# Two additions of the gated values on GpSimd, and a new order of the work on every engine

**Profiler page.** One profiled execution on the slowest core, in us unless ns is written; L12 is line 12 of the kernel. 1 busy time (PEld: TensorE's weight loads), 2 busy tenths in 40 slices (PEclk: granted clock), 3 DMA queues, 4 the chain that ended last, 5 costly groups with the idle time before them and its releaser, 6 DMA issues.

```text
span 1311.5 us, 36778 instructions
## 1 busy us (share of the span) xinstructions
PE 1183.2 (90%) x12884; PEld 870.6 (66%) x12884; DVE 1125.4 (86%) x3503; ACT 1001.2 (76%) x3586; POOL 730.7 (56%) x404
## 2 busy tenths in 40 slices
PE   3689999999999999999999999999999999999875
PEld 2566766766776676677667667766766776676642
DVE  4678998899899889989988998998898899898852
ACT  2478888788888878878887887888788787877742
POOL 1556556655655665565566556556655655655520
PEclk9799999999999999999999999999999999999976
DMA  3000000000000000000000000000000000000000
GB/s 86 11 10 17 12 17 16 8 16 16 12 12 16 16 8 16 16 11 14 16 16 8 16 16 12 13 16 16 8 16 16 10 14 16 16 8 14 10 3 6
DMA packets 45099, 19.72 MB, mean 15 GB/s; under 512 B 9541, under 2 KB 44679, under 8 KB 45066
## 3 DMA queue, kind: packets, MB, share of 16 engines
q1 hardware_dynamic: 44202, 19.03, 5.2%
q10 hardware_dynamic: 864, 0.26, 0.1%
HBM read 15.08 MB, written 4.19 MB: 15 GB/s over the span
## 4 chain that ended last, share of the span: by engine, by line
PE 51%; ACT 33%; DVE 8%; issue 4%; POOL 2%; SPq 1%; DMA 0%; DVEq 0%; POOLq 0%
PE bank L553 40%; ACT c_E L457 15%; PE bank L556 11%; ACT b_E L441 8%; ACT d_XP L370 3%; ACT b_PT L370 2%; POOL ln_r L330 2%; ACT b_O L370 2%; ACT b_xn L493 1%; DVE ln_mv L855 1%; ACT c_OT L370 1%; SPq L273 1%; DVE b_cmp L890 1%; DVE d_s L981 0%; DVE b_cmp L891 0%
## 5 line engine op out<-in xcount | busy, mean ns | idle before, releaser
L352 POOL TENSOR_TENSOR z_P<-b_O,b_cf 128x2560 f32<-128x2560 f32 x64 | 290.7, 4542 | 26.6 <-DVE b_cf L947 26.6
L344 POOL TENSOR_TENSOR b_VP<-b_wv,b_GX 128x2560 f32<-128x2560 f32 x64 | 286.6, 4479 | 23.5 <-DVE b_wv L907 23.5
L336 POOL TENSOR_TENSOR a_xb<-xin,a_bv 128x128 f32<-128x128 f32 x64 | 29.0, 453 | 402.2 <-DVE x L882 402.2
L457 ACT ACTIVATE c_E<-bank,c_max 128x64 f32<-128x64 f32 x1024 | 232.4, 412 | 1.1 <-DVE c_max L918 1.1
L553 PE MATMUL bank<-W1K,d_XP 128*128 128x512 f32 x384 | 189.1, 630 | 0.0
L370 ACT ACTIVATE b_O<-bank 128x260 f32<-128x260 f32 x128 | 42.6, 385 | 139.9 <-PE bank L553 139.9
L553 PEld LDWEIGHTS bank<-W1K,d_XP 128*128 128x128 f32 x384 | 70.0, 196 | 79.7 <-issue 79.7
L441 ACT ACTIVATE b_E<-bank,b_max 128x64 f32<-128x64 f32 x512 | 116.0, 410 | 3.4 <-DVE b_max L913 3.4
L330 POOL TENSOR_TENSOR ln_r<-ln_v,halfneg 128x3 f32<-128x3 f32 x68 | 58.6, 862 | 87.7 <-DVE ln_v L862 84.5
L925 DVE TENSOR_TENSOR z<-z_P 128x1280 f32<-128x1280 f32 x64 | 102.2, 1597 | 0.0
L918 DVE TENSOR_REDUCE c_max<-bank 128x8 f32<-128x512 f32 x128 | 87.7, 685 | 12.2 <-PE bank L553 12.2
(11 more groups left out here) (172 smaller groups left out, 3368.1 us busy)
## 6 DMA issues: line engine op xcount, KB each, us to landing
cin<-ctx_dram SPq DMA_DIRECT2D x128, 64.0 KB, 1.9
xin<-x_dram SPq DMA_DIRECT2D x64, 64.0 KB, 1.8
out_dram<-y SPq DMA_DIRECT2D x64, 64.0 KB, 1.6
mrow<-mask_dram SPq DMA_DIRECT2D x64, 4.1 KB
m_wk<-m_wk_dram SPq DMA_DIRECT2D x1, 256.0 KB, 3.3
m_wq<-m_wq_dram SPq DMA_DIRECT2D x1, 256.0 KB, 3.6
w1raw<-w_dram SPq DMA_DIRECT2D x1, 256.0 KB
w2raw<-w_dram SPq DMA_DIRECT2D x1, 256.0 KB
```

The costliest lines, as they stand in the source:

```text
L344: sig(nc.gpsimd.tensor_tensor(b_VP[:, :, :, :], g, v, ALU.mult), "b_VP")
L352: sig(nc.gpsimd.tensor_tensor(z_P[:, :, :, :], a, c, ALU.mult), "z_ZP")
L457: last = nc.scalar.activation(c_E[:, h, g % J4, g // J4, :], bk[:, g * SEQ:(g + 1) * SEQ], ACT.Exp, bias=c_max[:, h, g:g + 1])
```

**Old kernel.**

- time, median of 3 (lowest to highest): 1315.16 us (1312.47 to 1316.79)
- the profiled execution: own time / span: 1313.4 us / 1311.5 us
- one step in the middle (start of z_P 598.76 to 617.89 us): 19.13 us
- busy between 600 and 700 us: PE, DVE, ACT, POOL: 94.58, 90.18, 81.85, 61.03 us
- granted clock of TensorE in that stretch: 1.00

**Task.**

```python
def _L0_ffn_ref(x, Wq, Wk, Ws, Wd, Wv, Wo):      # 8 heads of 64, 5 experts, 2 chosen
    ...
    gl_v = (x @ Ws).reshape(b, t, h, e)
    wv = _topk_mask(gl_v, SEL) * jax.nn.sigmoid(gl_v)
    xv = jnp.einsum('btd,edk->btek', x, Wv)
    v = jnp.einsum('bthe,btek->bhtk', wv, xv)
    scores = jnp.einsum('bhid,bhjd->bhij', q * scale, k)
    probs = jax.nn.softmax(scores, axis=-1)
    attn = jnp.einsum('bhij,bhjd->bihd', probs, v)
    gl_o = (x @ Wd).reshape(b, t, h, e)
    mask_o = _topk_mask(gl_o, SEL)
    out = jnp.einsum('bthe,bthk,ekd->btd', mask_o, attn, Wo)
    return out
...
x = x + _L0_xattn_ref(_layernorm(x, axis=-1), ctx_1024, ctx_1024, ...)   # a_: one head of 128
x = x + _L0_ffn_ref(_layernorm(x, axis=-1), ...)                        # b_ and z_: above
x = x + _L1_xattn_ref(_layernorm(x, axis=-1), ctx_1024, ctx_1024, mask_BxS2_bf1, ...)  # c_: 16 heads of 8
x = x + _L1_ffn_ref(_layernorm(x, axis=-1), ...)  # d_: quantised 128 -> 512, three taps, silu, quantised 512 -> 128
```

**Patch.** GpSimd makes the second and third addition of the gated values (b_V2 and b_V) in a part of its own, b_vadd, right after b_vprod; VectorE keeps the first. The lists of all five engines are in another order. Several lists begin at another point of the same cycle, so that a part late in a list with one lag less stands for the same part early in the list before. A few semaphore waits are left out or stand on another engine.

```diff
--- before.py
+++ after.py
@@ -280,6 +280,7 @@
                 sp.dma_start(cin[i][:, :], ctx_rows[bass.ds(t * TOK, TOK), :]).then_inc(x_in[i], 16)
 
             def load1(t, i):
+                need(sp, "c_T", t - 1)
                 need(sp, "c_ng", t - 1)
                 sp.dma_start(cin1[i][:, :], ctx_rows[bass.ds(t * TOK, TOK), :]).then_inc(c_in[i], 16)
                 sp.dma_start(mrow[i][:, :], mask_row[:, bass.ds(t * TOK, TOK)].broadcast_to([MR, TOK])).then_inc(c_in[i], 16)
@@ -289,7 +290,7 @@
                 sp.dma_start(out_rows[bass.ds(t * TOK, TOK), :], y[i][:, :]).then_inc(y_out[i], 16)
 
             run(sp, [
-                (-1, load), (-1, first), (2, load1), (0, late), (5, store)])
+                (-1, load), (-1, first), (2, load1), (5, store), (0, late)])
             for i in range(2):
                 sp.wait_ge(y_out[i], 16 * (TILES // 2))
 
@@ -343,6 +344,13 @@
                 v = b_GX[:, 2 * NG:].rearrange("p (e k) -> p e k", e=E).unsqueeze(1).broadcast_to([P, H0, E, DH])
                 sig(nc.gpsimd.tensor_tensor(b_VP[:, :, :, :], g, v, ALU.mult), "b_VP")
 
+            def b_vadd(t, i):
+
+                need(pool, "b_V1", t + 1)
+                sig(nc.gpsimd.tensor_tensor(b_V2[:, :, :], b_V1[:, :, 0, :], b_V1[:, :, 1, :], ALU.add), "b_V2")
+                need(pool, "b_V2", t + 1)
+                sig(nc.gpsimd.tensor_tensor(b_V[:, :, 0:DH], b_V2[:, :, :], b_VP[:, :, 4, :], ALU.add), "b_V")
+
             def z_prod(t, i):
 
                 need(pool, "b_cf", t + 1)
@@ -356,8 +364,8 @@
 
             rstd_x3 = rstd("x3")
             run(pool, [
-                (-1, first), (5, rstd_x3), (4, c_bias_add), (2, b_vprod), (0, a_bias), (1, ln_pow), (1, late),
-                (2, z_prod)])
+                (2, b_vprod), (0, first), (2, b_vadd), (4, c_bias_add), (0, a_bias), (2, late), (1, ln_pow),
+                (2, z_prod), (4, rstd_x3)])
 
         @block.scalar
         def _(act):
@@ -370,6 +378,7 @@
                 return sig(nc.scalar.activation(o, i_, ACT.Copy), name)
 
             def c_masks(t, i):
+                act.wait_ge(c_in[i], tile_dmas(t, i))
                 sig(nc.scalar.activation(c_ng[:, :], mrow[i][:, :], ACT.Copy, bias=-MASK_BIG, scale=MASK_BIG), "c_ng")
 
             def b_xt(t, i):
@@ -411,11 +420,11 @@
                 copy(b_K[:, :, :].rearrange("p j s -> p (j s)"), b1[:, :], "b_K")
 
             def c_qs(t, i):
-                need(act, "c_qkv", t + 1)
                 sig(nc.scalar.activation(c_Q[:, :], c0[:, 0:P], ACT.Identity, bias=c_bq[:, :], scale=float(HD) ** -0.5),
                     "c_Q")
 
             def c_vs(t, i):
+                need(act, "c_qkv", t + 1)
                 for b in range(2):
                     rows = slice(64 * b, 64 * b + 64)
                     copy(c_V[rows, :, b, 0:HD], c0[rows, 2 * P:3 * P].rearrange("p (h d) -> p h d", h=H1), f"c_V{b}")
@@ -498,10 +507,10 @@
             c_norm = norm_of(2, x2, c_xn, "c_xn", "c_T")
             c_exps0, c_exps1, c_pt0, c_pt1 = c_exps(0, c0), c_exps(1, c1), c_pt(0, c0), c_pt(1, c1)
             run(act, [
-                (2, b_qs), (2, b_ks), (0, a_norm), (5, d_xt), (4, c_exps0), (2, b_exp), (4, c_exps1), (2, b_pt),
-                (1, a_pt), (4, c_pt0), (3, z_t), (4, c_pt1), (5, d_tanh), (2, b_os), (4, c_ot), (0, a_xt),
-                (1, b_norm), (3, c_norm), (1, b_xt), (0, a_qkvs), (3, c_xt), (1, b_gxs), (5, d_gt), (1, b_tanh),
-                (3, c_masks), (3, c_qs), (3, c_vs), (0, a_exp)])
+                (1, a_pt), (2, b_qs), (5, d_xt), (4, c_exps0), (2, b_exp), (4, c_exps1), (2, b_pt), (5, d_tanh),
+                (3, z_t), (4, c_pt0), (4, c_pt1), (2, b_os), (1, b_norm), (4, c_ot), (3, c_masks), (0, a_xt),
+                (1, b_xt), (5, d_gt), (3, c_norm), (0, a_qkvs), (1, b_gxs), (-1, a_norm), (1, b_tanh), (3, c_xt),
+                (0, a_exp), (3, c_vs), (3, c_qs), (1, b_ks)])
 
         @block.tensor
         def _(pe):
@@ -562,19 +571,16 @@
 
             def c_turn(t, i):
                 need(pe, "c_xn", t + 1)
-                pe.wait_ge(c_in[i], tile_dmas(t, i))
                 need(pe, "c_x3", t)
                 turn(c0[:, 0:P], c_xn[:, :])
                 sig(turn(c0[:, P:2 * P], cin1[i][:, :]), "c_T")
 
             def d_turn(t, i):
                 need(pe, "d_q3", t + 1)
-                need(pe, "d_GTs", t)
                 sig(turn(d0[:, 0:P], d_q3[:, :]), "d_T")
 
             def a_turn(t, i):
                 need(pe, "a_xn", t + 1)
-                pe.wait_ge(x_in[i], tile_dmas(t, i))
                 need(pe, "a_x1", t)
                 turn(bA[:, 0:P], a_xn[:, :])
                 sig(turn(bA[:, P:2 * P], cin[i][:, :]), "a_T")
@@ -608,7 +614,6 @@
             def d_hidden(t, i):
 
                 need(pe, "d_XP", t + 1)
-                need(pe, "d_out", t)
                 mm(d1[:, :], onesb[0:3, :], CB[:, :], True, False)
                 mm(d1[:, :], d_XP[:, 1, :], W1K[:, 1, :], False, False)
                 need(pe, "d_XL", t + 1)
@@ -617,7 +622,7 @@
                 sig(mm(d1[:, :], d_XP[:, 2, :], W1K[:, 2, :], False, True), "d_y")
 
             def b_scores(t, i):
-                need(pe, "b_K", t + 1)
+                need(pe, "b_Q", t + 1)
                 gate(pe, "pe")
                 for j in range(J0):
                     for b in range(2):
@@ -634,7 +639,7 @@
                 sig(mm(bA[:, 0:P], batch_b[:, 0, :], batch_b[:, 1, :], False, True), "a_S")
 
             def c_scores(t, i):
-                for e in ("c_KM", "c_ng", "c_V1"):
+                for e in ("c_Q", "c_KM", "c_V1"):
                     need(pe, e, t + 1)
                 for q, bk in ((0, c0), (32, c1)):
                     masked = c_ng[q:q + 1, :].rearrange("p (b k) -> p b k", b=2).unsqueeze(2)
@@ -706,6 +711,7 @@
                 sig(last, "c_O")
 
             def b_values(t, i):
+                need(pe, "b_P", t + 1)
                 need(pe, "b_V", t + 1)
                 need(pe, "z_x2", t)
                 gate(pe, "pe")
@@ -732,11 +738,11 @@
 
             c_turnp0, c_turnp1 = c_turnp(0, c0), c_turnp(1, c1)
             run(pe, [
-                (4, c_turnp0), (3, z_turn), (4, late_end), (4, c_turnp1), (1, a_mix), (3, z_down), (3, late_rest),
-                (4, c_values), (2, b_values), (4, c_turno), (0, a_turn), (0, first), (2, late_taps), (4, c_down),
-                (1, b_turn), (0, a_proj), (3, c_turn), (1, b_gatevals), (5, d_turng), (0, a_scores),
-                (0, late_sums), (3, c_proj), (1, b_queries), (1, b_keys), (3, c_scores), (4, d_turn), (5, d_down),
-                (1, b_scores), (0, a_turnp), (4, d_hidden), (1, b_turnp)])
+                (-1, first), (0, a_turn), (3, late_rest), (0, late_sums), (4, c_turno), (5, d_turng), (1, b_turn),
+                (4, c_down), (0, a_proj), (1, b_gatevals), (1, late_taps), (5, d_down), (3, c_turn), (0, a_scores),
+                (1, b_keys), (3, c_proj), (1, b_queries), (0, a_turnp), (3, c_scores), (4, d_turn), (3, late_end),
+                (1, b_scores), (4, d_hidden), (3, c_turnp0), (0, a_mix), (1, b_turnp), (2, z_turn), (3, c_turnp1),
+                (2, z_down), (3, c_values), (1, b_values)])
 
         @block.vector
         def _(dve):
@@ -932,10 +938,6 @@
             def b_vsum(t, i):
                 need(dve, "b_VP", t + 1)
                 sig(v.tensor_tensor(b_V1[:, :, :, :], b_VP[:, :, 0:2, :], b_VP[:, :, 2:4, :], ALU.add), "b_V1")
-                need(dve, "b_V1", t + 1)
-                sig(v.tensor_tensor(b_V2[:, :, :], b_V1[:, :, 0, :], b_V1[:, :, 1, :], ALU.add), "b_V2")
-                need(dve, "b_V2", t + 1)
-                sig(v.tensor_tensor(b_V[:, :, 0:DH], b_V2[:, :, :], b_VP[:, :, 4, :], ALU.add), "b_V")
 
             def b_recips(t, i):
                 need(dve, "b_OS1", t + 1)
@@ -1001,7 +1003,6 @@
 
             def d_norm(t, i):
                 need(dve, "x3_rstd", t + 1)
-                need(dve, "d_GTs", t)
                 b = stat["x3"][i]
                 sig(v.tensor_scalar(d0[:, P:2 * P], x3[i][:, :], b[:, 6:7], b[:, 9:10], ALU.subtract, ALU.mult), "d_xn")
 
@@ -1042,14 +1043,14 @@
             aggr_x, aggr_x1, aggr_x2, aggr_x3 = aggr_to(0), aggr_to(1), aggr_to(2), aggr("x3")
             vareps_x3 = vareps("x3")
             run(dve, [
-                (2, b_maxes), (4, c_max1), (3, z_sum), (2, b_vsum), (3, z_end), (-1, bn_x), (1, a_end), (3, bn_x2),
-                (4, c_recips), (1, bn_x1), (3, aggr_x2), (-1, aggr_x), (1, aggr_x1), (4, c_normalise),
-                (1, ln_vareps), (5, d_silu), (2, b_recips), (1, ln_negmean), (2, b_coef), (3, late_rest),
-                (0, late_sums), (5, d_gabsmax), (-1, first), (5, d_grsc), (4, c_end), (4, bn_x3), (5, d_grcp),
-                (5, d_gscale), (4, aggr_x3), (1, late_taps), (2, late_copies), (4, vareps_x3), (1, b_compare),
-                (0, a_max), (0, late_scales), (1, b_ranks), (3, c_spread), (1, b_masks), (4, d_norm),
```

(10 more changed lines are left out.)

**Predicted.** The prediction took a ring of waits, closing once per 19.13 us step with no engine full, as the bound. Up to 0.8 us gained less 0.4 to 0.6 gave 0.2 per step, 13 us in all: 1315 to 1302 us, range 1268 to 1336.

**Effect.** Run time went up by 3.9%.

The kernel after takes 1367.45 us (median of 4, 1367.05 to 1367.56) against 1315.91 us for the kernel before on the same chips. The ratio is 1.0389, with a 95% interval of 1.0366 to 1.0412: slower by 52 us, outside the range of the prediction and on the other side of no change. The profiled execution has a span of 1365.6 us, 54.1 us more than before.

The account below looks back on a forecast made before the run.

Parts of the forecast that it names:

- The ring of waits: Whole kernel: waits closing once per step of 19.13 us, no engine full; 64 such steps plus fill and drain.
- no gain by itself: VectorE: losing two additions of 0.69 us, 1.38 us per step, gains nothing alone, because VectorE mostly waits for others.
- they fit, barely: GpSimd between b_V1 and b_values: additions of 1.1 us each, 2.3 to 2.4 us with handovers, in 2.5 us.
- The transposes of d_g move into the gap: TensorE: transposes of d_g, which waited 0.52 us, go ahead of the transpose of b_xn, where it waited 0.34 us.
- TensorE's two waits: TensorE's waits of 0.52 us for d_g and 0.34 us at b_xn's transpose: together up to 0.8 us gained per step.
- ScalarE gives back 0.4 to 0.6 us: ScalarE: c_ot, c_masks and a_xt between b_norm and b_xt, and tanh moved earlier, cost 0.4 to 0.6 us.
- Tanh ahead of the probability copies: ScalarE: tanh placed before the probability copies, counted within the 0.4 to 0.6 us given back.
- The net: Per step: gain of up to 0.8 us against 0.4 to 0.6 us given back, leaving 0.2 us, 64 times 13 us.
- The strongest way to the other side: Slower case: b_V or the copy of b_XT late, each step 0.3 us longer, 1334 us; chance of slower 0.37.

**Why the prediction was wrong.**

The main cause of the slowdown is the new order between the layer norm of block b and the transpose of d_q3. There ScalarE's copy b_GX, which hands VectorE the gate values, starts 0.60 us later after the layer norm b_xn (3.12 for 2.52 us), and the transpose of d_q3 (d_turn) comes 0.36 us later after that copy (5.12 for 4.76), in a step that comes 64 times. The new order delays both through TensorE's queue and ScalarE's. With that stretch alone put back, additions and SiLU left in their new places, the kernel took 1326.8 us instead of 1367.5, so 41 of the 52 us are there. Of the other 11, the additions alone, in the old order, cost 7 to 8 us.

*The ring of waits closes once per step, and one step is worth 64.* Right. The mean step went from 19.12 to 20.02 us, 58 us in 64 steps, and the span grew by 54.

*Taking two additions off VectorE is no gain by itself, because VectorE mostly waits for others.* Right as to the gain. With them alone on GpSimd in the old order the kernel took 1323.0 us, 0.7% more than before (interval 0.5% to 0.9%), and VectorE waited 1.68 us for the down projection before it could add its result (z_end). The reason was too broad: VectorE was busy 90.18 of 100 us between 600 and 700 us of the kernel before. What counted was this one wait. In the new order the relief is real but spent: SiLU and its maximum (0.70 and 0.69 us) stand in the freed place, and the leg from d_turn to the next b_xn is 11.82 us, as before. With the additions put back on VectorE in the new order the time rose to 1492.2 us.

*Each addition takes 1.1 us on GpSimd, and they fit, barely.* They fit almost, and the size was off: 1.27 us each. The line of 1.68 ns a value was drawn through a product whose inputs are broadcasts, z_P at 4541 ns for 2560 values. Through the two groups with plain inputs, 453 ns for 128 values and 1270 for 512, it is 2.13 ns a value. The Trainium skill, GPSIMD Engine Reference, section 3.1, puts two-input elementwise work on GpSimd at about 2.6 cycles an element. At the 1.2 GHz that it names this makes an estimate of 2.2 ns a value, and the trace agrees with it for plain inputs. In the new order b_V came 0.04 us before the value matmuls of block c ended, and the matmuls that read it started 0.06 us behind that end instead of 0.07 ahead of it. With the additions alone, in the old order, it came 0.08 us after that end.

*The transposes of d_g move into the gap ahead of the transpose of b_xn, and TensorE's two waits, up to 0.8 us per step, are won.* This is the step that failed. The waits of 0.52 us for d_g and 0.34 us for b_xn were counted as time that could be won, and none of it was. The tile views put 45.2 us of TensorE's idle time, matmuls and weight loads together over the whole span, down to d_g and 24.4 down to b_xn in the kernel before, and 38.2 and 31.1 in the kernel after: 69.6 us and 69.3 in sum. And the gap was no free place. In the kernel before, c_down (the down projection of block c) runs ahead of the transpose of b_xn. In the kernel after it runs behind it, ahead of the matmul of the gate values, which therefore starts 2.24 us after b_xn instead of 1.60. These are c_down and the matmul of the gate values in the kernel before, where b_xn starts at 617.73 us:

```profile
617.52 0.66 PE L553 MATMUL bank<-c_wo,c_OT 64*64 64x128 f32 x8 [0.38 <-ACT c_OT L370]
...
619.33 0.84 PE L553 MATMUL bank<-m_wg,b_XT 128*128 128x400 f32 x2
```

and in the kernel after, where b_xn starts at 609.83:

```profile
610.71 0.66 PE L562 MATMUL bank<-c_wo,c_OT 64*64 64x128 f32 x8
...
612.07 0.84 PE L562 MATMUL bank<-m_wg,b_XT 128*128 128x400 f32 x2
```

What d_turn waits for is not won by filling TensorE either: in both kernels it starts 0.06 to 0.07 us after VectorE's d_q3 ends, and d_q3 follows the gate values. (In the kernel before TensorE's own queue comes free at the same moment.) With c_down ahead of the transpose of b_xn too, the transposes of d_g, which wait for d_g, hold up that transpose itself. A kernel with them there took 1340.8 us, and one with them behind the gate values 1326.8 (the two also differ in the order of two earlier transposes, and the copy that c_down reads ended 0.12 and 0.14 us before b_xn started, so that order hardly explains it).

*ScalarE gives back 0.4 to 0.6 us.* The direction was right, the place was wrong. The copies and masks put between b_norm and b_xt (c_ot, c_masks, a_xt) cost little: b_XT starts 1.02 us after b_xn where it was 0.91. The larger part comes behind b_XT, and was not looked at: b_GX starts 2.10 us after b_XT, where it was 1.61. There the copy of d_g and the layer norm of block c (d_gt, c_norm) stand ahead of the copy of the gate values in ScalarE's list, and c_down ahead of their matmul in TensorE's. In the kernel after the matmul ends at 612.91 us, 0.04 us before b_GX starts, so TensorE ends this wait and ScalarE's queue is right behind it. A kernel in which TensorE had three parts moved back (c_down ahead of the transpose of b_xn, the projections of block c ahead of the keys of block b, and the down projection of block d behind d_turn), with the parts of ScalarE and VectorE that belong to them, shows ScalarE's queue: the matmul ended 0.47 us before b_GX, and the time was still 1363.7 us. With the rest of ScalarE's order put back as well (and the transpose of c_xn ahead of the gate values on TensorE, which it needs) it fell to 1340.8 us. So TensorE's queue alone didn't bring the loss back, nor is it all ScalarE's: by the timeline both hold b_GX in the kernel after. Tanh ahead of the probability copies, which was in the sum, can't be told apart: it lies between d_turn and the next b_xn, a stretch that kept its length while VectorE was relieved in it.

*The net is 0.2 us per step.* Up to 0.8 us less 0.4 to 0.6 is 0.2 to 0.4, and the lower end was taken. With nothing won by the transposes there was no gain to net: the stretches from b_xn to b_GX and from b_GX to d_turn together lost 0.96 us in the step shown, 0.89 in the mean of 40.

*The strongest way to the other side was b_V late or a late copy of b_XT, 0.3 us per step, 1334 us.* That was the right part of the ring, with a third of the size. The copy of b_XT itself came only 0.11 us later, and what comes between it and b_GX, and then d_turn, makes the rest.

The stretch from b_GX to d_turn grew by 0.36 us. VectorE has the last addition of block d (0.34 us) ahead of the ranks of the gates there, and TensorE makes the projections of block c behind the keys of block b. With those projections ahead of the keys this stretch was 0.12 us shorter and the kernel took 1361.0 us.

What stays open is how ScalarE's share divides among d_gt, c_norm, c_xt and c_masks, which were moved only together. No run put back ScalarE's order alone. As the matmul of the gate values ends only 0.04 us before b_GX in the kernel after, little can be expected of that between b_xn and b_GX.

**What to carry to other kernels.**

In a software pipeline that closes as a ring, idle time of the fullest engine isn't what a new order wins: name the chain that closes the ring, and add up what stands ahead of its links in every in-order queue, the lightly loaded ones too. Where two queues hold the same link at nearly the same time, putting back one of them shows nothing, and a single run can't clear it. Work taken off an engine counts only if that engine doesn't then wait for something else in the same place, and only if the place isn't filled again ahead of a link of the chain. To find where a steady step grew, cut it at three or four events in the timelines of both kernels; the legs point at the stretch, and one run with that stretch in the old order tests it.

**What the runs showed of the hardware.**

The first addition of z_sum on VectorE never ends less than 1.34 us after GpSimd's b_VP, whatever its start. In the timeline of the kernel before b_VP ends at 628.10 us and the addition at 629.44; in that of after they end at 621.18 and 622.53:

```profile
623.62 4.48 POOL L344 TENSOR_TENSOR b_VP<-b_wv,b_GX 128x2560 f32<-128x2560 f32 x1 [0.19 <-DVE b_wv L907]
...
627.89 1.55 DVE L925 TENSOR_TENSOR z<-z_P 128x1280 f32<-128x1280 f32 x1
```

```profile
616.70 4.48 POOL L345 TENSOR_TENSOR b_VP<-b_wv,b_GX 128x2560 f32<-128x2560 f32 x1 [1.43 <-DVE b_wv L913]
...
620.80 1.73 DVE L931 TENSOR_TENSOR z<-z_P 128x1280 f32<-128x1280 f32 x1
```

In the kernel with c_proj, d_down and c_down moved back on TensorE b_VP ends first, at 616.08 us, and the same addition takes 1.47 us:

```profile
611.60 4.48 POOL L345 TENSOR_TENSOR b_VP<-b_wv,b_GX 128x2560 f32<-128x2560 f32 x1 [1.01 <-DVE b_wv L915]
...
616.12 1.47 DVE L933 TENSOR_TENSOR z<-z_P 128x1280 f32<-128x1280 f32 x1
```

So it is held while GpSimd's product runs, and takes 0.26 us longer in the kernel after (1.73 for 1.47). Late gate values, and with them a late b_VP, could lengthen the step in this way too, but that is not shown: in that last kernel the leg from d_turn to the next b_xn is no shorter (11.89 us for 11.82). That a VectorE instruction with two inputs in SBUF is blocked whole by a GpSimd instruction that reads SBUF and started first is what the Trainium skill says, SBUF — State Buffer, section "SBUF: two separate sides". The traces agree, with 1.73 us beside GpSimd's product and 1.47 behind it. No run changed this overlap by itself.

Two products with broadcast inputs cost GpSimd 1.75 and 1.77 ns a value (4479 and 4541 ns for 2560), its plain additions 2.48 (1270 ns for 512) with their fixed part. And in the kernel with the additions put back on VectorE TensorE's granted clock fell to 0.50, the 1.2 GHz level, for some 3 us within single steps, after 8 us in which TensorE was busy 5.56 us.
